# Cross-attention of a decoder layer: last key tile scored first, values spread in one go, value products of two rounds together

## The chip, the cores and the metric

The kernel runs on one core of one Trainium2 chip. The metric is the device time of one execution in microseconds, as the median of several. Engines are named as in the profile: PE is the matrix engine, DVE the vector engine, ACT the scalar engine, POOL the GpSimd engine, and SP the engine that issues the transfers.

## The reference

One decoder layer over 32 batches of 56 tokens, width 256, all in fp32: self-attention, cross-attention over 1500 context rows, and a feed-forward part with low-rank experts, each with a residual and a layer norm. The change touches the cross-attention alone, with x as queries and the same context as keys and values:

```python
scores = jnp.einsum('bhqd,bhkd->bhqk', qh, kh) / math.sqrt(hd)      # 16 heads of 16
qi = jnp.arange(Sq)[:, None] + (Sk - Sq)                            # Sq 56, Sk 1500
ki = jnp.arange(Sk)[None, :]
scores = jnp.where((ki <= qi)[None, None], scores, MASKED_BIAS)     # only the last 55 keys
attn = jax.nn.softmax(scores, axis=-1)
out = jnp.einsum('bhqk,bhkd->bhqd', attn, vh)
x = _layernorm(x + out)
```

## The kernel before, in words

Cross-attention takes about 1,010 us of the span, between two stages that stay as they are. It is a loop of 16 bodies, index `i`; the middle 14 are one hardware loop (`Fori`). A body does two batches, `par` 0 and 1, and a batch takes 12 rounds, `h` 0 to 11. Round h covers a half of the heads `k`, a quarter `rr` (four heads), and a third `g` of the keys: four tiles of 125 keys. So h 0 to 2 are the three thirds for one set of heads, 3 to 5 for the next, and so on. Rounds with g = 2 (h = 2, 5, 8, 11) hold the last keys, in which the mask lies.

Every engine has its own program order, written out by hand, and engines wait for each other by semaphores. PE's order in a round before the change:

- `maxima_scores` (L687) twice: scores [queries x 500 keys] for a batch that is 9 rounds ahead, only to find each row's maximum. They go to a ring of three PSUM banks; a score may start when DVE has read the bank's previous content, three units back (`bank_free`).
- `keys` (L716): the scores of this round, now with keys on the partitions, 4 tiles for 2 pairs of heads. It waits for the exponentials two rounds back, since rounds share two pairs of banks.
- `values` (L746) of round h - 2: 16 products, each seen as two passes, that add probabilities times values into one bank. The weights are `cX`, the context spread out with ones beside it.
- `shift` (L732): adds minus the row maximum to the scores. In rounds with g = 2 it waits for the mask. ACT's `exponentials` (L908) follow.

In two rounds of each batch, h = 4 and h = 10, PE begins with `turn_max` (L696), the transpose of the row maxima found so far. For it DVE makes `nm` (`largest`, L813, in rounds 3 and 9), POOL splits it in two parts (`split`, L601 and L604), and PE then transposes. Everything behind the transpose on PE waits with it.

DVE does `maximum` (L802) for each of the two maxima scores, `mask` (L819, L823) between the two in rounds with g = 2, and in par 0, rounds 6 to 10, the layer norm of the body before, one step behind each maximum; `variance` (L856) comes behind the second maximum of round 8. POOL takes the reciprocal root of it (`deviation`, L619), and spreads the context: `widen` does 6 pieces, each two instructions (L613, L615). For par 1 they stand behind `deviation`, for par 0 of the next body behind `split(i, 3)`, and they wait for the context to be loaded (`load_natural`, L99), which SP issues after the shift of round 11. PE's `values` waits for pieces by `s_cx`.

These lines show how POOL's order is written, which its program alone sets:

```python
widen(i, 1, first_half)
split(i, 2)
widen(i, 1, second_half)
```

Of the kernel before, what the change touches and what calls it, by code (L numbers as in the profile page):

```python
# [13 lines left out]
B, T, D = 32, 56, 256  # L14
# [15 lines left out]
KT = 125  # L30
NT = SK // KT
UN = 500
NU = SK // UN
TU = UN // KT
NP = H // 2
RG = 4
# [480 lines left out]
def cross_attention(nc, a):  # L517

    with ExitStack() as ctx:
# [16 lines left out]
        pT = sb("probsT", [KT, 3, 2, RG * PR])  # L536
# [28 lines left out]
        with nc.Block() as block:  # L565
# [16 lines left out]
            def _(pool):  # L582
# [38 lines left out]
                def body(i, first, last):  # L621
                    first_half, second_half = range(PIECES // 2), range(PIECES // 2, PIECES)
# [4 lines left out]
                    widen(i, 1, first_half)  # L627
                    split(i, 2)
                    widen(i, 1, second_half)
# [4 lines left out]
                    if not last:  # L634
                        pool.wait_ge(s_pv, i * 2 * HR + HR)
                        widen(i + 1, 0, first_half)
                        split(i, 4)
                        widen(i + 1, 0, second_half)
# [17 lines left out]
            def _(pe):  # L656
# [49 lines left out]
                def keys(i, par, h):  # L706

                    k, rr, g = half_round(h)
                    if not (isinstance(i, int) and i == 0 and par == 0 and h < 2):

                        pe.wait_ge(s_ex, i * 2 * HR + par * HR + h - 1)
                    for t in range(4):
                        for j in range(PG):
# [4 lines left out]
                                qbd[rows, par, k, :, :].rearrange("p h n -> p (h n)"), start=(t == 0), stop=False,  # L718
                                skip_group_check=True)
                            if g == NU - 1 and t == 3:  # L720
                                last.then_inc(s_st, 1)

                def shift(i, par, h):
# [4 lines left out]
                    if g == NU - 1:  # L728
                        pe.wait_ge(s_tm, i * 8 + par * 4 + h // NU + 1)
# [6 lines left out]
                def values(i, par, h):  # L736

                    k, rr, g = half_round(h)
                    if h < NU:
# [3 lines left out]
                    for t in range(4):  # L743
                        for c in range(RG):
# [3 lines left out]
                                pT[:, h % 3, c // 2, t * PR + c % 2 * T:t * PR + (c % 2 + 1) * T],  # L748
                                start=(g == 0 and t == 0), stop=(g == NU - 1 and t == 3), skip_group_check=True)
                    last.then_inc(s_pv, 1)  # L750

                def body(i, first, last_body):
                    for par in range(2):
                        for h in range(HR):
                            if h in MU and not (last_body and par == 1 and h == MU[1]):
# [6 lines left out]
                            if par == 0 and h == 0:  # L762
                                if first:
                                    pe.wait_ge(s_sel, 2)
# [818 lines left out]
```

## Time and profile before

| | |
|---|---|
| median of 3 executions | 1816.47 us (1812.13 to 1821.13) |
| the profiled execution, its own time | 1818.34 us |
| its span in the profile | 1816.5 us |
| busy: PE, DVE, ACT, POOL | 78%, 61%, 33%, 27% |
| granted TensorE clock, mean | 0.884 of full |
| cross-attention's first and last exponentials | 239.12 and 1249.38 us |

No engine is busy all the time. The busy shares are means over three unlike stages; the order of events within one body of the loop says more, and the rows below follow one body, the one that begins near 877 us. A timeline row gives the start of the first of xN instructions, the time from there to the end of the last, and in brackets the idle time ahead on its engine with what ended it.

### The profile page before, as it was taken

How to read it: one execution, taken by the hardware profiler on the slowest of the kernel's cores; microseconds unless marked ns; L12 is line 12 of the kernel's file. 1: busy time of each engine (PE TensorE's matmuls, PEld its weight loads, DVE VectorE, ACT ScalarE, POOL GpSimd, SP SyncE). 2: the span in 40 equal slices, each digit the busy share in tenths (PEclk: the TensorE clock that was granted, in tenths of full speed). 3: DMA queues.
4: the chain of work that ended last, by engine and by line, in shares of the span. 5: the costliest groups of instructions: out<-in, count | busy, mean ns of one | idle time of the engine just before them, and what ended most of it. 6: DMA issues, size and time to landing. Idle time of an engine off the chain costs nothing. (4 is left out here: it accounts for less than half of the span.)

```text
span 1816.5 us, 57965 instructions
## 1 busy us (share of the span) xinstructions
PE 1415.5 (78%) x23828; PEld 1013.5 (56%) x23828; DVE 1113.0 (61%) x2487; ACT 608.0 (33%) x949; POOL 491.1 (27%) x922
## 2 busy tenths in 40 slices
PE   5677588887887878788788787887767877877876
PEld 2444366676776667677677666775333534434433
DVE  1777466565565556556556555662487497586585
ACT  1233133333333333333333333333422424224221
POOL 2544222112121121211212112120044254253243
PEclk9777689898998999989899899998878988978987
DMA  7100013332322332333232233223310000000000
GB/s 211 38 0 0 1 49 109 109 99 71 122 87 95 114 93 90 97 110 99 71 122 87 95 114 93 90 79 117 93 35 1 11 0 1 11 0 0 10 1 11
DMA packets 68652, 119.77 MB, mean 66 GB/s; under 512 B 2508, under 2 KB 56908, under 8 KB 68300
## 3 DMA queue, kind: packets, MB, share of 16 engines
q1 hardware_dynamic: 68428, 116.28, 20.1%
q8 instruction: 202, 3.31, 0.8%
q14 instruction: 22, 0.18, 0.0%
HBM read 114.43 MB, written 1.84 MB: 64 GB/s over the span
## 5 line engine op out<-in xcount | busy, mean ns | idle before, releaser
L802 DVE TENSOR_REDUCE mx<-ps 112x1 f32<-112x500 f32 (+1 forms) x768 | 488.9, 653 | 416.0 <-PE ps L687 416.0
L908 ACT ACTIVATE probsT<-ps 125x896 f32<-125x896 f32 x384 | 352.2, 917 | 605.8 <-PE ps L732 602.3
L687 PE MATMUL ps<-ctxT,qbd 32*112 32x500 f32 x1536 | 491.0, 684 | 64.9 <-issue 43.6
L716 PE MATMUL ps<-qbd,ctxT 32*125 32x112 f32 x6144 | 456.1, 290 | 0.5 <-issue 0.5
L716 PEld LDWEIGHTS ps<-qbd,ctxT 32*125 32x125 f32 x6144 | 410.0, 199 | 3.2 <-issue 0.9
L732 PE MATMUL ps<-mT,sel 32*125 32x448 f32 x768 | 187.0, 483 | 77.7 <-DVE ps L823 77.3
L746 PE MATMUL ps<-probsT,ctx_ones 125*32 125x56 f32 x12288 | 242.2, 222 | 0.6 <-ACT probsT L908 0.5
L1231 PE MATMUL ps<-u_stacked,step 128*128 128x448 f32 x384 | 148.3, 476 | 83.0 <-DVE gated L1457 58.5
L746 PEld LDWEIGHTS ps<-probsT,ctx_ones 125*32 125x32 f32 x12288 | 183.0, 114 | 45.7 <-issue 8.0
L1442 DVE TENSOR_TENSOR weighted<-gated,we 128x448 f32<-128x448 f32 x192 | 205.4, 1071 | 0.5 <-PE ps L1214 0.5
L687 PEld LDWEIGHTS ps<-ctxT,qbd 32*112 32x112 f32 x1536 | 148.5, 185 | 98.1 <-issue 52.0
L1321 ACT ACTIVATE silu<-ps 128x448 f32<-128x448 f32 x192 | 103.9, 544 | 295.3 <-PE ps L1231 295.1
L1114 POOL TENSOR_TENSOR acc<-acc,weighted 128x448 f32<-128x448 f32 x144 | 165.6, 1151 | 111.3 <-DVE weighted L1442 111.3
L1231 PEld LDWEIGHTS ps<-u_stacked,step 128*128 128x128 f32 x384 | 71.2, 217 | 166.4 <-ACT silu L1321 92.6
L1457 DVE TENSOR_TENSOR gated<-silu,ps 128x448 f32<-128x448 f32 x192 | 117.6, 612 | 63.1 <-ACT silu L1321 62.0
L732 PEld LDWEIGHTS ps<-mT,sel 32*125 32x125 f32 x768 | 72.8, 186 | 118.5 <-DVE ps L823 96.7
L615 POOL COPY ctx_ones<-ctxN 125x480 f32<-125x480 f32 x192 | 111.9, 583 | 0.0
L1205 PE MATMUL ps<-x2T,w 128*128 128x448 f32 x192 | 103.5, 673 | 5.9 <-ACT silu L1321 5.2
L601 POOL TENSOR_TENSOR nm_split<-nm,unit 112x4 fp32r<-112x4 f32 x64 | 13.2, 206 | 342.5 <-DVE nm L813 342.2
L613 POOL TENSOR_TENSOR ctx_ones<-ctxN,unit 125x32 f32<-125x32 f32 x192 | 45.9, 239 | 159.9 <-DMA ctxN<-in_ctx 149.5
L619 POOL TENSOR_TENSOR rs<-va,mh 128x1 f32<-128x1 f32 x16 | 8.8, 548 | 224.5 <-DVE va L856 224.5
L1205 PEld LDWEIGHTS ps<-x2T,w 128*128 128x128 f32 x192 | 44.6, 239 | 41.8 <-issue 30.6
(143 smaller groups left out, 1340.4 us busy)
## 6 DMA issues: line engine op xcount, KB each, us to landing
ctxT<-in_ctxT SPq DMA_DIRECT2D x64, 750.0 KB, 4.5
ctxN<-in_ctx SPq DMA_DIRECT2D x32, 1500.0 KB
step_raw<-in_b13T SPq DMA_DIRECT2D x4, 768.0 KB, 5.0
acc<-in_b13T SPq DMA_DIRECT2D x4, 768.0 KB, 4.9
xT<-in_xT SPq DMA_DIRECT2D x1, 1792.0 KB, 9.3
X<-in_x SPq DMA_DIRECT2D x2, 896.0 KB
out<-ends SPq DMA_DIRECT2D x32, 56.0 KB
w<-in_w13T SPq DMA_DIRECT2D x1, 1536.0 KB, 8.4
```

The costliest lines, as they stand in the source:

```text
L615: nc.gpsimd.tensor_copy(cX[:, par, t, 1:H, 0:DH], nat[:, par, t, 1:H, :]).then_inc(s_cx, 1)
L687: nc.tensor.matmul(ps[0:PR, bank, 0:UN], qbd[rows, npar, k, :, :].rearrange("p h n -> p (h n)"), cT[rows, npar, k, u * UN:(u + 1) * UN], s ...
L716: last = nc.tensor.matmul(ps[0:KT, 2 * (h % 2) + j, t * PR:(t + 1) * PR], cT[rows, par, k, at:at + KT], qbd[rows, par, k, :, :].rearrange( ...
L732: nc.tensor.matmul(ps[0:KT, 2 * (h % 2) + j, 0:RG * PR], sel[rows, :], mT[rows, k:k + 1, :].to_broadcast([32, RG, PR]), start=False, stop= ...
L746: last = nc.tensor.matmul(ps[32 * c:32 * c + 32, O, (2 * k + rr) * T:(2 * k + rr + 1) * T], w, pT[:, h % 3, c // 2, t * PR + c % 2 * T:t * ...
L802: nc.vector.reduce_max(mx[:, p, u:u + 1], ps[0:PR, bank, 0:free], AX.X).then_inc(s_mx, 1)
L908: nc.scalar.activation(pT[:, h % 3, :, :], ps[0:KT, bank:bank + 2, 0:RG * PR], ACT.Exp).then_inc(s_ex, 1)
L1114: nc.gpsimd.tensor_tensor(acc[0:w, f, :], acc[0:w, f, :], wt[0:w, n % RING, :], ALU.add).then_inc(s_ac, 1)
L1205: nc.tensor.matmul(ps[:, hb(f) + v, 0:CT], w13[:, v, k, f * P:(f + 1) * P], xT[:, k, :, :, 0:T], start=(k == 0), stop=False, skip_group_ch ...
L1231: last = nc.tensor.matmul(ps[:, hb(f) + v, 0:CT], step13[:, v, e, f * P:(f + 1) * P], um[:, v, e, :], start=False, stop=True, skip_group_c ...
L1442: v.tensor_tensor(wt[:, n % RING, :], pg[:, n % 3, :], we[:, FE[n][1], :], ALU.mult).then_inc(s_wg, 1)
L1457: v.tensor_tensor(pg[:, n % 3, :], si[:, n % 2, :], ps[:, hb(f) + 1, 0:CT], ALU.mult).then_inc(s_pg, 1)
```

## The change

Four things change. (1) In rounds with g = 2 the tile with the last keys (tile 3) is scored first, right behind the previous shift; DVE masks it ahead of the round's first maximum, and PE waits for the mask ahead of tiles 0 to 2, no longer ahead of the shift. (2) Value products run only in odd rounds, those of rounds h - 3 and h - 2 back to back; in rounds 5 and 11 they stand between tile 3 and the maxima scores. (3) The probabilities get a fourth buffer. (4) POOL spreads all 6 pieces in one go, and `split` comes behind them.

```diff
-        pT = sb("probsT", [KT, 3, 2, RG * PR])
+        pT = sb("probsT", [KT, 4, 2, RG * PR])
...
-                    widen(i, 1, first_half)
+                    widen(i, 1, range(PIECES))
                     split(i, 2)
-                    widen(i, 1, second_half)
...
                         pool.wait_ge(s_pv, i * 2 * HR + HR)
-                        widen(i + 1, 0, first_half)
+                        widen(i + 1, 0, range(PIECES))
                         split(i, 4)
-                        widen(i + 1, 0, second_half)
...
-                def keys(i, par, h):
+                def keys(i, par, h, tiles):
 
                     k, rr, g = half_round(h)
-                    if not (isinstance(i, int) and i == 0 and par == 0 and h < 2):
+                    last_first = g == NU - 1
+                    if last_first and 0 in tiles:
+
+                        pe.wait_ge(s_tm, i * 8 + par * 4 + h // NU + 1)
+                    elif not (isinstance(i, int) and i == 0 and par == 0 and h < 2):
 
                         pe.wait_ge(s_ex, i * 2 * HR + par * HR + h - 1)
-                    for t in range(4):
+                    for t in tiles:
...
-                    if g == NU - 1:
-                        pe.wait_ge(s_tm, i * 8 + par * 4 + h // NU + 1)
...
+                def attend(i, par, h, first):
+                    if h % 2 == 0:
+                        return
+                    for back in (3, 2):
+                        if h >= back:
+                            values(i, par, h - back)
+                        elif not (first and par == 0):
+                            values(i - 1 + par, 1 - par, HR + h - back)
...
+                            if h % NU == NU - 1:
+                                keys(i, par, h, (3,))
+                                attend(i, par, h, first)
                             if not (last_body and par == 1 and h >= LEAD):
                                 for j in range(PG):
                                     maxima_scores(i, par, h, j, first)
...
-                            keys(i, par, h)
-                            if h >= 2:
-                                values(i, par, h - 2)
-                            elif not (first and par == 0):
-                                values(i - 1 + par, 1 - par, HR + h - 2)
+                            if h % NU == NU - 1:
+                                keys(i, par, h, (0, 1, 2))
+                            else:
+                                keys(i, par, h, (0, 1, 2, 3))
+                                attend(i, par, h, first)
                             shift(i, par, h)
...
+                                if j == 0 and h % NU == NU - 1:
+                                    mask(i, par, h)
                                 if scored:
                                     maximum(i, par, h, j)
                                 if j == 0:
-                                    if h % NU == NU - 1:
-                                        mask(i, par, h)
...
-                        act.wait_ge(s_pv, i * 2 * HR + par * HR + h - 2)
+                        act.wait_ge(s_pv, i * 2 * HR + par * HR + h - 3)
```

On PE, rounds 4 and 5 of par 0 in the loop (behind the transpose) stood so before; L716 are the key tiles, L746 the values, L687 the maxima scores, L732 the shift, and REGISTER_ALU rows set a number to wait for:

```order
L716 MATMUL ps<-qbd,ctxT 125x112 x8
L746 MATMUL ps<-probsT,ctx_ones 32x56 x16
L732 MATMUL ps<-mT,sel 125x448 x2
L687 MATMUL ps<-ctxT,qbd 112x500
L673 REGISTER_ALU
L687 MATMUL ps<-ctxT,qbd 112x500
L711 REGISTER_ALU
L716 MATMUL ps<-qbd,ctxT 125x112 x8
L746 MATMUL ps<-probsT,ctx_ones 32x56 x16
L729 REGISTER_ALU
L732 MATMUL ps<-mT,sel 125x448 x2
```

The same two rounds in the changed kernel (key tiles are L717 here, shift L731, maxima scores L684):

```order
L717 MATMUL ps<-qbd,ctxT 125x112 x8
L731 MATMUL ps<-mT,sel 125x448 x2
L712 REGISTER_ALU
L717 MATMUL ps<-qbd,ctxT 125x112 x2
L740 REGISTER_ALU
L746 MATMUL ps<-probsT,ctx_ones 32x56 x32
L684 MATMUL ps<-ctxT,qbd 112x500
L670 REGISTER_ALU
L684 MATMUL ps<-ctxT,qbd 112x500
L709 REGISTER_ALU
L717 MATMUL ps<-qbd,ctxT 125x112 x6
L731 MATMUL ps<-mT,sel 125x448 x2
```

The even round has lost its values, and the odd round has both blocks ahead of its maxima scores; the wait for the mask moved from ahead of the shift (L729) to ahead of the last six key products (L709).

On POOL, in the loop, the third piece of `widen` and what followed it before (L613 and L615 are one piece, L601 and L604 the split):

```order
L613 TENSOR_TENSOR ctx_ones<-ctxN,unit 125x2x16
L615 COPY ctx_ones<-ctxN 125x2x15x16
L597 REGISTER_ALU
L601 TENSOR_TENSOR nm_split<-nm,unit 112x4
L604 TENSOR_TENSOR nm_split<-nm,nm_split 112x4
L613 TENSOR_TENSOR ctx_ones<-ctxN,unit 125x2x16
L615 COPY ctx_ones<-ctxN 125x2x15x16
```

In the changed kernel, the fourth to sixth piece and what follows:

```order
L613 TENSOR_TENSOR ctx_ones<-ctxN,unit 125x2x16
L615 COPY ctx_ones<-ctxN 125x2x15x16
L613 TENSOR_TENSOR ctx_ones<-ctxN,unit 125x2x16
L615 COPY ctx_ones<-ctxN 125x2x15x16
L613 TENSOR_TENSOR ctx_ones<-ctxN,unit 125x2x16
L615 COPY ctx_ones<-ctxN 125x2x15x16
L597 REGISTER_ALU
L601 TENSOR_TENSOR nm_split<-nm,unit 112x4
L604 TENSOR_TENSOR nm_split<-nm,nm_split 112x4
L629 ISA
L591 ISA
```

Three pieces stood ahead of the split and three behind it; now all six stand ahead, in both batches.

## Rows read from the trace of the kernel before

**Rows 1.** Timeline of ACT: exponentials that open two bodies, and rounds 11 to 17.

```profile
877.51 0.92 ACT L908 ACTIVATE probsT<-ps 125x896 f32<-125x896 f32 x1 [6.48 <-PE ps L732]
...
908.04 0.92 ACT L908 ACTIVATE probsT<-ps 125x896 f32<-125x896 f32 x1 [1.86 <-PE ps L732]
909.94 0.92 ACT L908 ACTIVATE probsT<-ps 125x896 f32<-125x896 f32 x1 [0.98 <-PE ps L732]
...
911.79 0.92 ACT L908 ACTIVATE probsT<-ps 125x896 f32<-125x896 f32 x1
914.24 0.92 ACT L908 ACTIVATE probsT<-ps 125x896 f32<-125x896 f32 x1 [1.53 <-PE ps L732]
916.44 0.92 ACT L908 ACTIVATE probsT<-ps 125x896 f32<-125x896 f32 x1 [1.29 <-PE ps L732]
...
919.02 0.92 ACT L908 ACTIVATE probsT<-ps 125x896 f32<-125x896 f32 x1 [1.51 <-PE ps L732]
921.55 0.92 ACT L908 ACTIVATE probsT<-ps 125x896 f32<-125x896 f32 x1 [1.61 <-PE ps L732]
...
942.01 0.92 ACT L908 ACTIVATE probsT<-ps 125x896 f32<-125x896 f32 x1 [6.07 <-PE ps L732]
```

**Rows 2.** Waits within 358:1136 (twelve bodies): total us, times, longest.

```profile
PE ps L732 <- DVE ps L823: 61.5, 96, 0.7
...
PE ps L696 <- POOL nm_split L604: 29.5, 48, 1.7
```

**Rows 3.** Timeline of PE: the points between which the cycle is measured.

```profile
865.25 0.69 PE L687 MATMUL ps<-ctxT,qbd 32*112 32x500 f32 x2
...
869.50 0.47 PE L732 MATMUL ps<-mT,sel 32*125 32x448 f32 x2 [0.64 <-DVE ps L823]
...
889.05 0.47 PE L732 MATMUL ps<-mT,sel 32*125 32x448 f32 x2 [0.57 <-DVE ps L823]
...
901.45 0.32 PE L696 MATMUL ps<-cst,nm_split 112*128 112x112 f32 x1 [1.70 <-POOL nm_split L604]
901.69 0.78 PE L687 MATMUL ps<-ctxT,qbd 32*112 32x500 f32 x2
...
907.42 0.47 PE L732 MATMUL ps<-mT,sel 32*125 32x448 f32 x2 [0.69 <-DVE ps L823]
...
930.18 0.68 PE L687 MATMUL ps<-ctxT,qbd 32*112 32x500 f32 x2
```

**Rows 4.** Timeline of POOL in the same body.

```profile
898.73 0.24 POOL L613 TENSOR_TENSOR ctx_ones<-ctxN,unit 125x32 f32<-125x32 f32 x1
...
900.90 0.21 POOL L601 TENSOR_TENSOR nm_split<-nm,unit 112x4 fp32r<-112x4 f32 x1
...
926.89 0.24 POOL L613 TENSOR_TENSOR ctx_ones<-ctxN,unit 125x32 f32<-125x32 f32 x1 [10.43 <-DMA ctxN<-in_ctx]
...
929.39 0.20 POOL L601 TENSOR_TENSOR nm_split<-nm,unit 112x4 fp32r<-112x4 f32 x1 [0.29 <-DVE nm L813]
```

**Rows 5.** Timeline of SP: the issue of the context for par 0.

```profile
908.62 0.29 SPq L99 DMA_DIRECT2D ctxN<-in_ctx  x1
```

**Rows 6.** Timeline of DVE: variance, a mask, and a pair of maxima.

```profile
897.98 0.15 DVE L856 TENSOR_SCALAR va<-mv 128x1 f32<-128x1 f32 x1
...
913.18 0.46 DVE L823 COPY_PREDICATED_SCALAR ps<-cst,fill 61x224 f32 x1
...
931.31 1.27 DVE L802 TENSOR_REDUCE mx<-ps 112x1 f32<-112x500 f32 x2 [1.41 <-PE ps L687]
```

**Rows 7.** Timeline of PE: the block of values of an ordinary round.

```profile
910.65 0.60 PE L746 MATMUL ps<-probsT,ctx_ones 125*32 125x56 f32 x32
911.18 0.47 PE L732 MATMUL ps<-mT,sel 32*125 32x448 f32 x2
```

**Rows 8.** Timeline of PE, window 910.71:910.72: the last key pass before it.

```profile
910.45 0.27 PE L716 MATMUL ps<-qbd,ctxT 32*125 32x112 f32 x1
```

**Rows 9.** Timeline of PE, window 911.03:911.19: the last value passes.

```profile
910.82 0.43 PE L746 MATMUL ps<-probsT,ctx_ones 125*32 125x56 f32 x20
```

**Rows 10.** Busy time by stretch; PEclk is the granted clock.

```profile
899.00:906.00 7.00, 5.30 (x107) 4.45 (x95) 2.54 (x6) 1.92 (x3) 4.48 (x13) 0.76 0.01 2
...
920.00:935.00 15.00, 12.77 (x359) 10.67 (x346) 10.51 (x32) 5.66 (x7) 4.78 (x14) 1.00 0.33 90
```

More of the change, by code:

```diff
@@ L621, in body @@
                 def body(i, first, last):
-                    first_half, second_half = range(PIECES // 2), range(PIECES // 2, PIECES)
                     split(i, 1)
@@ L717, in keys @@
                                 ps[0:KT, 2 * (h % 2) + j, t * PR:(t + 1) * PR], cT[rows, par, k, at:at + KT],
-                                qbd[rows, par, k, :, :].rearrange("p h n -> p (h n)"), start=(t == 0), stop=False,
+                                qbd[rows, par, k, :, :].rearrange("p h n -> p (h n)"), start=(t == (3 if last_first else 0)), stop=False,
                                 skip_group_check=True)
-                            if g == NU - 1 and t == 3:
+                            if last_first and t == 3:
                                 last.then_inc(s_st, 1)
@@ L738, in values @@
                     k, rr, g = half_round(h)
+                    pe.wait_ge(s_ex, i * 2 * HR + par * HR + h + 1)
                     if h < NU:
@@ L747, in values @@
                                 ps[32 * c:32 * c + 32, O, (2 * k + rr) * T:(2 * k + rr + 1) * T], w,
-                                pT[:, h % 3, c // 2, t * PR + c % 2 * T:t * PR + (c % 2 + 1) * T],
+                                pT[:, h % 4, c // 2, t * PR + c % 2 * T:t * PR + (c % 2 + 1) * T],
                                 start=(g == 0 and t == 0), stop=(g == NU - 1 and t == 3), skip_group_check=True)
                     last.then_inc(s_pv, 1)
+                def attend(i, par, h, first):
[6 more added lines that the diff above has]
+                            values(i - 1 + par, 1 - par, HR + h - back)
                 def body(i, first, last_body):
@@ L754, in body @@
                         for h in range(HR):
+                            if par == 0 and h == 0 and first:
+                                pe.wait_ge(s_sel, 2)
                             if h in MU and not (last_body and par == 1 and h == MU[1]):
@@ L761, in body @@
                                     maxima_scores(i, par, h, j, first)
-                            if par == 0 and h == 0:
-                                if first:
-                                    pe.wait_ge(s_sel, 2)
-                            keys(i, par, h)
-                            if h >= 2:
-                                values(i, par, h - 2)
-                            elif not (first and par == 0):
-                                values(i - 1 + par, 1 - par, HR + h - 2)
+                            if h % NU == NU - 1:
[3 more added lines that the diff above has]
+                                attend(i, par, h, first)
                             shift(i, par, h)
@@ L903, in exponentials @@
                     act.wait_ge(s_ma, i * 4 * HR + par * 2 * HR + 2 * h + 2)
-                    if not (isinstance(i, int) and i == 0 and par == 0 and h < 3):
-                        act.wait_ge(s_pv, i * 2 * HR + par * HR + h - 2)
+                    if not (isinstance(i, int) and i == 0 and par == 0 and h < 4):
+                        act.wait_ge(s_pv, i * 2 * HR + par * HR + h - 3)
                     bank = 2 * (h % 2)
-                    nc.scalar.activation(pT[:, h % 3, :, :], ps[0:KT, bank:bank + 2, 0:RG * PR],
+                    nc.scalar.activation(pT[:, h % 4, :, :], ps[0:KT, bank:bank + 2, 0:RG * PR],
                                          ACT.Exp).then_inc(s_ex, 1)
```

## Prediction

> **What bounds the kernel now.** The change touches only cross-attention, so I first measured its period. Two exponentials that open bodies are 64.50 us apart [rows 1]. PE does the same 24 rounds in each, yet a round takes 1.85 us at best and 2.45 to 2.58 in others [rows 1]: PE waits. The table of waits gives two reasons that bear on the change: 96 waits for the mask, 0.64 us each, and 48 waits of the transposed row maximum for POOL, 29.5 us in all [rows 2]. The second is uneven. The timeline of PE shows one of 1.70 us at 901.45 [rows 3], twelve of which would be 20 of the 29.5. So I laid the timelines of POOL, SP and DVE beside it.
>
> At 901.45, DVE's variance has ended at 898.13 (897.98 + 0.15) [rows 6]. POOL takes the root, begins to spread the context at 898.73, and splits the maxima at 900.90 after three pieces, 2.17 us later [rows 4]. PE's first score behind the transpose starts 0.79 us after that, at 901.69 [rows 3]. So here the pieces ahead of the split are on the chain that sets the end. In the other batch the pieces start at 926.89, when the load ends for which POOL idled 10.43 us; the split at 929.39 waits a last 0.29 us for DVE [rows 4]. Here the three pieces just fit. SP issued that load at 908.62, behind the shift of round 11 at 907.42 [rows 3, 5], so the first piece comes 19.47 us after that shift, however fast PE is.
>
> I cut one period, from PE's first score behind the transpose of round 10 of par 1 to the next such score, into six stretches [rows 3, 6]:
> - C, 865.25 to the shift of round 11: 4.25 us
> - D, over the loop's branch, to the shift of round 5 of par 0 at 889.05: 19.55
> - E, to the end of the variance at 898.13: 9.08
> - F, to the score at 901.69: 3.56
> - A, to the shift of round 11 of par 0 at 907.42: 5.73
> - B, to the score at 930.18: 22.76
>
> They sum to 64.93 us. F is POOL's alone; B is the load plus POOL, or PE's rounds, whichever is longer.
>
> **The widening in one go: +2.17 and +1.84 us.** In F three more pieces stand ahead of the split, at the pace shown: 2.17 us. F becomes 5.73. In B the six pieces last from 926.89 to 931.23; with the 0.79 us from split to score, the score is due at 932.02 instead of 930.18: +1.84, B = 24.60. PE needs less than that: by the sums below it would be there after some 22.3 us, so whatever PE gains in these rounds is waited away. Behind the late transpose everything on PE is queued: scores, keys, values, the next load's shift. What the three pieces used to hide behind, rounds of PE after the transpose, now hides nothing. The other side of the move, pieces ready sooner, is worth nothing: no wait of PE for them is among the longest.
>
> **The PE order.** First the price of a block of values. The last key pass starts at 910.45 [rows 8], the block at 910.65, the shift at 911.18 [rows 7]. The last 20 value passes start from 910.82 to 911.04 (the group ends 0.43 later, the last pass lasts 0.21) [rows 9], so 32 more passes cost about 0.39 us. Taking a block out of a round saves 0.53 + 0.20, less one slot of a key pair, about 0.11 (eight slots share some 0.85 us): 0.62. Adding one to a round that has one costs 0.39. So two ordinary rounds could go from 3.70 to 3.47 us: 0.23 less for each pair. From below this is bounded by 0 if the switch costs the same in a double block, from above by 0.34.
>
> The Trainium skill (TensorEngine Tiling (Array Packing), Key Properties) states that changing the tiling mode drains the engine, and values use column tiles where keys use row tiles. The trace agrees: 0.20 us in and 0.14 us out, against 0.11 for the next slot. By that rule alone, 192 switches there and back fewer, at about 0.24, would be 46 us less.
>
> Second, what the saving meets. A maxima score may start only when DVE has read the one three units back. From a score to its maximum's start are 1.13 us (930.18 to 931.31) and the maximum takes some 0.65 [rows 3, 6]; with the semaphore a score needs about 1.85 us after the one three units back. That is just an ordinary round's length [rows 1]. An even round now ends at 1.23, so the second score of the odd round waits, and behind it the odd round's keys. The ring takes back part of the gain.
>
> Third, the mask: tile 3's keys start 0.31 us after the shift, their results and DVE's 0.46 us [rows 6] with its small memset and two semaphores end near 1.3. In an even last-key round only the maxima scores stand in between, so PE still waits, but less; in an odd one two value blocks do, and the wait is nearly gone.
>
> Six rounds, taken in turn with these prices, shift to shift, before as in [rows 1], now as estimated: 1.90 to 1.93 (ring behind the late scores of the round before), 1.85 to 2.29 (second block), 2.45 to 2.07 (no values, mask wait 0.5), 2.20 to 2.41, 2.58 to 1.65 (no values, and the transpose's maxima are ready sooner), 2.53 to 2.62 (two blocks ahead of the scores). Sum 13.51 to 12.97: 0.54 us less per six rounds. Bounds: +0.3 (ring costs the whole gain) and -2.0 (it costs nothing and all mask waits go).
>
> Now the other stretches. D has a branch and two rounds at low clock, where I take -0.1, and four rounds of the kind above, worth -1.0: -1.2 us with a little for the block gone at low clock (bounds -2.5 and -0.3). E: round 7's scores wait for the layer norm's divide, so the values that stood in round 6 were free there and now stand behind it in round 7; +0.15 (-0.3 to +0.4). A: the even round 10 has no values, the odd 11 has two blocks and no mask wait: -0.7 (-1.3 to 0).
>
> **The clock.** The stretch with the 1.70 us wait had a mean granted clock of 0.76, that is 2.4 GHz with half of it at 1.2; the one with the other transpose, without such a wait, had 1.00 [rows 10]. The same two rounds cost 5.73 us there (A) and 4.25 here (C): 1.48 us for the low clock. With B's new wait PE idles some 2.3 us ahead of C, longer than 1.70, so the low clock should come there as well. C at full clock would be 3.55; with it up to 5.03. I take 4.60: +0.35.
>
> **Sum.** F +2.17, B +1.84, E +0.15, C +0.35, D -1.20, A -0.70: +2.61 us a period, from 64.9 to 67.5. Fourteen periods: +36.5. The first body has only B's part, the last has no scores in most of par 1 and gains about 2: together -1. The profiled execution took 1818.3 us (1816.5 span and 1.8 around it); +35.5 is 1853.8. That execution was 1.9 us above the median of 1816.47, so I forecast 1852 us. The two POOL terms, +4.0 a period or 56 us, are the surest; the gains of -2 or so are the least sure. The fourth buffer costs nothing (the exponential still waits for values four rounds back, done a round before); a missing one would stall ACT, which idles 0.98 us and more in nearly every round.
>
> **Rivals.**
> - No measurable change. PE's order gains up to its bounds, D -2.5, A -1.3, C -0.7 (no low clock), so -4.5 against +4.0: -0.5 a period, 1810 us; with three quarters of that, about 1825. For it: the waits for the mask are 5 us a period in all. Against it: the ring at 1.85, and 0.5 us of mask wait left in even rounds. Chance 0.17.
> - Faster: the transpose does not wait for the spreading after all, because the first piece starts over 2.2 us earlier relative to the maxima, in both batches. Then +4.0 goes and -1.4 a period stays: 1797 us. Against it: both starts hang on things the change leaves alone, the variance and the load. Decides if the first piece is over 2.2 us ahead of where it was. Chance 0.06. If PE alone set the pace and the drain rule gave its 46 us, it would be 1770; chance 0.02.
> - Slower still: the longer idle times (about 4 us ahead of A, 2.3 ahead of C) bring the low clock for all of both stretches, as behind the loop's branch: 1.5 us more a period, 1873 us. Chance 0.15.
> - The forecast itself, 1838 to 1864 on its own: 0.60.
>
> **How the numbers follow.** Faster or slower by under 0.5% (9 us) is what a measurement of this kernel can hardly tell from none. Faster holds the third case, 0.08; the first rival gives 0.15 to no change and 0.02 above it; the rest is slower, 0.77. The range takes in most of the slower rival and the upper part of the no-change case: 1818 to 1874.
>
> **What would show it.** Right: the split at L601 starts about 4.3 us behind the first piece in both batches; PE's wait ahead of the transpose grows to about 4 us in round 10 of par 0 and 2 or more in par 1; the period is near 67.5 us; waits for the mask in even last-key rounds near 0.5, few in odd ones; scores of odd rounds wait for maxima; granted clock in cross-attention lower. Wrong: the transposes come at most 1 us later than before, or the period shrinks; or the six rounds without POOL's part take under 12.3 us, which would make the ring no bound.

## The result, and the profile after

| | before | changed |
|---|---|---|
| median of 4 executions | 1817.33 us | 1867.45 us |
| lowest to highest | 1812.13 to 1821.13 | 1860.50 to 1870.75 |
| the profiled execution, its own time | 1818.34 us | 1868.67 us |
| its span | 1816.5 us | 1866.8 us |
| granted TensorE clock, mean | 0.884 | 0.857 |

The changed kernel is slower: its time is 1.0273 times that before, with a 95% interval of 1.0233 to 1.0312. The forecast was 1852 us with a range of 1818 to 1874, so the direction and the range held, and the forecast itself was 15 us low.

The page of the changed kernel, span and busy time of the engines:

```profile
span 1866.8 us, 58004 instructions
...
PE 1492.0 (80%) x23828; PEld 1042.9 (56%) x23828; DVE 1112.4 (60%) x2487; ACT 608.1 (33%) x949; POOL 491.9 (26%) x922
```

PE runs the same number of instructions, yet is busy longer: a matmul at the low clock counts for longer (a maxima score took 684 ns in the mean before, 700 after). The windows over the 14 bodies of the hardware loop show both effects. First the kernel before, then the changed one; the columns are start:end and length, busy us of PE, PEld, DVE, ACT and POOL, PE's granted clock, DMA share and GB/s:

```profile
292.00:1195.00 903.00, 741.00 (x18252) 625.37 (x18252) 527.64 (x1499) 328.31 (x420) 171.81 (x518) 0.92 0.31 98
```

```profile
294.00:1246.00 952.00, 814.96 (x18256) 654.50 (x18255) 528.23 (x1498) 328.92 (x420) 171.72 (x518) 0.87 0.29 93
```

The loop takes 49 us more, which is nearly all of the 50.3 us by which the span grew. PE's longest waits in it, changed kernel (total us, times, longest):

```profile
PE ps L693 <- POOL nm_split L604: 57.7, 21, 3.7
PE ps L684 <- issue: 26.2, 10, 3.1
PE ps L717 <- issue: 16.7, 14, 1.8
PE ps L717 <- DVE ps L834: 11.8, 51, 0.3
...
PE ps L684 <- DVE mx L815: 10.3, 16, 2.6
```

Against [rows 2], the wait for the mask fell from 0.64 us to 0.23 (11.8 by 51), and the wait of the transpose for POOL rose to 2.7 us (57.7 by 21) with up to 3.7. It is 3.69 us in round 10 of par 0 in all 14 bodies, and in round 10 of par 1 it comes in six bodies only, with 0.38 to 2.21 us. New is a standstill ahead of the keys (L717) that the profile puts down to nothing but issue.

PE in body 7, the places that answer to [rows 3]: the score behind the transpose of par 1, the shift of round 11, the first score behind the branch, the shift of round 5, the transpose of par 0 with its score, the shift of round 11, and again the transpose of par 1 with what precedes it:

```profile
692.51 1.18 PE L684 MATMUL ps<-ctxT,qbd 32*112 32x500 f32 x2
...
697.42 0.45 PE L731 MATMUL ps<-mT,sel 32*125 32x448 f32 x2
...
700.58 1.28 PE L684 MATMUL ps<-ctxT,qbd 32*112 32x500 f32 x2 [2.70 <-issue]
...
715.56 0.45 PE L731 MATMUL ps<-mT,sel 32*125 32x448 f32 x2
...
730.04 0.31 PE L693 MATMUL ps<-cst,nm_split 112*128 112x112 f32 x1 [3.69 <-POOL nm_split L604]
730.28 0.91 PE L684 MATMUL ps<-ctxT,qbd 32*112 32x500 f32 x2
...
735.01 0.45 PE L731 MATMUL ps<-mT,sel 32*125 32x448 f32 x2
...
755.59 0.58 PE L717 MATMUL ps<-qbd,ctxT 32*125 32x112 f32 x7 [1.03 <-issue]
...
759.82 0.32 PE L693 MATMUL ps<-cst,nm_split 112*128 112x112 f32 x1 [1.17 <-POOL nm_split L604]
760.06 0.68 PE L684 MATMUL ps<-ctxT,qbd 32*112 32x500 f32 x2
```

POOL in the same body, first piece and split of both batches, as in [rows 4]:

```profile
725.15 0.24 POOL L613 TENSOR_TENSOR ctx_ones<-ctxN,unit 125x32 f32<-125x32 f32 x1
...
729.50 0.21 POOL L601 TENSOR_TENSOR nm_split<-nm,unit 112x4 fp32r<-112x4 f32 x1
...
754.92 0.24 POOL L613 TENSOR_TENSOR ctx_ones<-ctxN,unit 125x32 f32<-125x32 f32 x1 [10.45 <-DMA ctxN<-in_ctx]
...
759.27 0.21 POOL L601 TENSOR_TENSOR nm_split<-nm,unit 112x4 fp32r<-112x4 f32 x1
```

The split begins 4.35 us behind the first piece in both batches (729.50 - 725.15, 759.27 - 754.92), where three pieces had taken 2.17 and the other batch 2.50. The load of par 1 again sets the pace: POOL idles 10.45 us for it, and its first piece comes 19.91 us behind the shift at 735.01. So the six stretches can be cut as before. Their means over all 14 periods, cut in the same way for both kernels (the prediction cut one body, so "before" differs a little from it):

| | C | D | E | F | A | B | period |
|---|---|---|---|---|---|---|---|
| before, us | 4.21 | 19.09 | 9.05 | 3.56 | 5.76 | 22.85 | 64.52 |
| changed, us | 4.29 | 18.32 | 9.15 | 5.76 | 4.89 | 25.59 | 68.00 |
| difference | +0.08 | -0.77 | +0.10 | +2.20 | -0.87 | +2.74 | +3.48 |
| forecast | +0.35 | -1.20 | +0.15 | +2.17 | -0.70 | +1.84 | +2.61 |

Fourteen times 3.48 is 48.7 of the 50.3 us by which the span grew. The forecast falls short by 0.87 a period, and B alone is off by 0.90; the other five together are right to 0.03, since their errors cancel (D +0.43, C -0.27, A -0.17).

**Why B is longer.** Over the 14 bodies B is 19.53 (load, against 19.47 in the forecast) + 4.88 (first piece to split, against 4.34) + 1.17 (split to score, against 0.79). In six bodies it is 24.5 to 25.1, as forecast: there PE waits for POOL. In three (1, 2 and 10) it is 27.1 to 27.4, and in five 25.3 to 25.8. In these eight PE does not wait for POOL at the transpose, because it is late itself. In the five it stood still in round 20, and rounds 21 and 22 ran in part at low clock. In the three, low clock in rounds 12 and 13 comes on top. POOL and PE in body 2:

```profile
419.12 0.58 POOL L615 COPY ctx_ones<-ctxN 125x480 f32<-125x480 f32 x1
422.32 0.20 POOL L601 TENSOR_TENSOR nm_split<-nm,unit 112x4 fp32r<-112x4 f32 x1 [2.62 <-DVE nm L824]
```

```profile
419.15 0.58 PE L717 MATMUL ps<-qbd,ctxT 32*125 32x112 f32 x7 [0.69 <-issue]
...
421.60 1.72 PE L746 MATMUL ps<-probsT,ctx_ones 125*32 125x56 f32 x64
423.25 0.52 PE L731 MATMUL ps<-mT,sel 32*125 32x448 f32 x2
423.70 0.32 PE L693 MATMUL ps<-cst,nm_split 112*128 112x112 f32 x1
```

POOL has spread all pieces by 419.70 and then waits 2.62 us for the maxima, which wait for PE's scores. PE stood still at 419.15, the double block behind it took 1.72 us instead of 0.99, and the transpose came straight behind the shift. The windows tell why: rounds 12 and 13 of body 2, the same rounds of body 7, and the stretch ahead of the transpose in body 2.

```profile
397.00:403.50 6.50, 6.50 (x108) 5.24 (x108) 4.13 (x10) 1.83 (x2) 0.70 (x2) 0.54 0.47 153
735.50:740.00 4.50, 4.33 (x110) 3.25 (x112) 3.97 (x10) 1.91 (x3) 0.70 (x2) 1.00 0.57 185
416.00:423.00 7.00, 6.09 (x161) 4.75 (x152) 3.70 (x12) 1.83 (x2) 4.11 (x13) 0.79 0.07 25
```

In body 2 the granted clock was 0.54 in rounds 12 and 13 and 0.79 ahead of the transpose, mixtures of 2.4 and 1.2 GHz; in body 7 rounds 12 and 13 had 1.00. The rounds 12 and 13 of body 2 (counted over the body, 12 being round 0 of par 1) lasted 3.55 and 3.32 us instead of 2.43 and 2.35. Why the low clock lasted into round 13 in just three bodies is not shown.

### The profile page after: what moved, and what is told of

The parts are those of the page before. It is cut to its first block and busy times, and to the rows that moved or that the text cites. A ratio compares the mean times of both kernels' runs of the same rounds, so it can differ in the third digit from the quotient of the medians.

```text
span 1866.8 us, 58004 instructions
## 1 busy us (share of the span) xinstructions
PE 1492.0 (80%) x23828; PEld 1042.9 (56%) x23828; DVE 1112.4 (60%) x2487; ACT 608.1 (33%) x949; POOL 491.9 (26%) x922
## 3 DMA queue, kind: packets, MB, share of 16 engines
HBM read 114.43 MB, written 1.84 MB: 62 GB/s over the span
## 5 line engine op out<-in xcount | busy, mean ns | idle before, releaser
L684 PE MATMUL ps<-ctxT,qbd 32*112 32x500 f32 x1536 | 537.2, 700 | 60.6 <-issue 26.2
L717 PE MATMUL ps<-qbd,ctxT 32*125 32x112 f32 x6144 | 509.9, 304 | 31.2 <-issue 16.7
L717 PEld LDWEIGHTS ps<-qbd,ctxT 32*125 32x125 f32 x6144 | 445.1, 208 | 84.1 <-DVE ps L834 63.4
L684 PEld LDWEIGHTS ps<-ctxT,qbd 32*112 32x112 f32 x1536 | 164.5, 189 | 136.7 <-DVE mx L815 46.5
L746 PE MATMUL ps<-probsT,ctx_ones 125*32 125x56 f32 x12288 | 222.4, 234 | 0.6 <-ACT probsT L919 0.6
L746 PEld LDWEIGHTS ps<-probsT,ctx_ones 125*32 125x32 f32 x12288 | 192.1, 124 | 29.9 <-issue 13.9
L731 PE MATMUL ps<-mT,sel 32*125 32x448 f32 x768 | 192.2, 489 | 0.0
L615 POOL COPY ctx_ones<-ctxN 125x480 f32<-125x480 f32 x192 | 111.8, 582 | 0.0
L601 POOL TENSOR_TENSOR nm_split<-nm,unit 112x4 fp32r<-112x4 f32 x64 | 13.1, 205 | 349.7 <-DVE nm L824 349.7
L731 PEld LDWEIGHTS ps<-mT,sel 32*125 32x125 f32 x768 | 81.8, 202 | 11.4 <-issue 0.4
L613 POOL TENSOR_TENSOR ctx_ones<-ctxN,unit 125x32 f32<-125x32 f32 x192 | 45.8, 239 | 145.6 <-DMA ctxN<-in_ctx 137.2
L693 PE MATMUL ps<-cst,nm_split 112*128 112x112 f32 x64 | 21.4, 335 | 67.4 <-POOL nm_split L604 64.9
L591 POOL TENSOR_TENSOR qbd<-X1T,cst 128x112 f32<-128x112 f32 x64 | 22.4, 372 | 176.9 <-PE ps L731 176.8
```

The source lines that it names most:

```text
L684: nc.tensor.matmul(ps[0:PR, bank, 0:UN], qbd[rows, npar, k, :, :].rearrange("p h n -> p (h n)"), cT[rows, npar, k, u * UN:(u + 1) * UN], s ...
L717: last = nc.tensor.matmul(ps[0:KT, 2 * (h % 2) + j, t * PR:(t + 1) * PR], cT[rows, par, k, at:at + KT], qbd[rows, par, k, :, :].rearrange( ...
L731: nc.tensor.matmul(ps[0:KT, 2 * (h % 2) + j, 0:RG * PR], sel[rows, :], mT[rows, k:k + 1, :].to_broadcast([32, RG, PR]), start=False, stop= ...
L746: last = nc.tensor.matmul(ps[32 * c:32 * c + 32, O, (2 * k + rr) * T:(2 * k + rr + 1) * T], w, pT[:, h % 4, c // 2, t * PR + c % 2 * T:t * ...
```

## The experiments

The theory of the prediction, P: three more pieces of spreading lie on the chain ahead of both transposes and cost some 4 us a period, and PE's new order by itself gains about half as much, limited by the ring of three PSUM banks. The rivals: the loss lies in PE's new order, or in the low clock and PE's standstills that the new waits bring. Each label names its kernel. Stretches are means over the 14 periods, in us:

| | C | D | E | F | A | B | period | PE clock in the loop |
|---|---|---|---|---|---|---|---|---|
| before | 4.21 | 19.09 | 9.05 | 3.56 | 5.76 | 22.85 | 64.52 | 0.92 |
| changed | 4.29 | 18.32 | 9.15 | 5.76 | 4.89 | 25.59 | 68.00 | 0.87 |
| e1 | 3.84 | 18.08 | 9.00 | 3.56 | 4.22 | 24.18 | 62.87 | 0.92 |
| e2 | 5.18 | 19.22 | 9.05 | 5.87 | 6.27 | 24.78 | 70.38 | 0.89 |
| e3 | 4.04 | 20.44 | 11.18 | 3.61 | 5.07 | 25.20 | 69.54 | 0.84 |
| e4 | 4.09 | 17.67 | 9.92 | 3.61 | 5.85 | 30.61 | 71.75 | 0.82 |
| e5 | 3.83 | 18.64 | 9.03 | 2.11 | 3.94 | 24.53 | 62.09 | 0.90 |
| e6 | 4.21 | 18.73 | 9.06 | 2.11 | 4.24 | 22.75 | 61.09 | 0.95 |
| e7 | 3.51 | 17.21 | 8.21 | 2.39 | 3.47 | 23.90 | 58.69 | 0.92 |
| e9 | 3.62 | 20.30 | 9.03 | 2.11 | 3.94 | 22.75 | 61.75 | 0.93 |
| e10 | 3.98 | 20.63 | 9.23 | 5.85 | 5.39 | 24.81 | 69.90 | 0.86 |
| e11 | 3.62 | 20.92 | 9.11 | 5.73 | 3.94 | 24.66 | 67.99 | 0.90 |

### The halves of the change: e1 and e2

The changed kernel with POOL's old order (both places alike):

```diff
-                    widen(i, 1, range(PIECES))
+                    widen(i, 1, range(PIECES // 2))
                     split(i, 2)
+                    widen(i, 1, range(PIECES // 2, PIECES))
```

> The changed kernel with POOL's three pieces ahead of and behind the split again, as before; PE's and DVE's new order and the fourth buffer stay. Theory P (POOL's order makes the loss, PE's order gains): stretch F falls back to 3.56 us and B to about 22.9, C often at full clock with 3.6, D stays near 18.3 and A near 4.7; period 62 us, time 1778 to 1800 us, so 1 to 2% faster than the kernel before. Rival Q (PE's own order makes the loss, by the ring of maxima and the double blocks): the time stays above 1840 us.

Measured: 1796.6 us against 1819.2 before, ratio 0.9893 [0.9825, 0.9961], so a gain of 7 to 32 us; F is back at 3.56. The reverse, the kernel before with all six pieces ahead of the split:

```diff
-                    widen(i, 1, first_half)
+                    widen(i, 1, range(PIECES))
                     split(i, 2)
-                    widen(i, 1, second_half)
```

> The kernel before with all six pieces ahead of the split, nothing else. Theory P: F 5.73 us, B 24.6, and a low clock in C as well, so C 5.2; period about 69.8 us, time 1870 to 1895 us, slower than the whole change since PE's gains are missing. Rival Q: under 1840 us, since POOL has time to spare.

Measured: 1904.8 us, ratio 1.0500 [1.0446, 1.0554], a little above what was expected. F and B grow by 2.31 and 1.93, and C and A by 0.97 and 0.51, though not an instruction in them changed. PE's longest wait in e2:

```profile
PE ps L694 <- POOL nm_split L604: 92.0, 55, 3.9
```

So the loss is POOL's order, +86 us alone, and PE's order gains some 23 us alone. Together they make +50 and not +63: the two are not independent, and what of the 13 us is waiting that overlaps was not separated.

### The halves of PE's order: e3 and e4

Both keep POOL's old order. In e3 values run in pairs, but tile 3 is not scored first, and the mask stands between the maxima as before:

```diff
-                            if h % NU == NU - 1:
-                                keys(i, par, h, (3,))
-                                attend(i, par, h, first)
...
+                            keys(i, par, h, (0, 1, 2, 3))
+                            attend(i, par, h, first)
```

> Values in pairs in odd rounds and four probability buffers, but key tiles in the old order, the mask between the two maxima, POOL as before. Theory P: the even round behind the transpose loses its values (2.6 to about 1.7 us), ordinary pairs gain nothing because the second score of the odd round waits for DVE (1.90 + 1.85 become about 3.8 in sum), last-key rounds stay at 2.52; period -0.8 to -1.6 us, time 1795 to 1806 us. If switching between row and column tiles were what counts (rival S), ordinary pairs fall by 0.24 us each to 3.5 and the time below 1785 us.

Measured: 1883.6 us, ratio 1.0354 [1.0310, 1.0398]. The expectation missed by some 80 us. In e4 tile 3 is scored first, but every round does one block of values, in last-key rounds between tile 3 and the scores:

```diff
-                    if h % 2 == 0:
-                        return
-                    for back in (3, 2):
+                    for back in (2,):
```

> Last key tile first and mask ahead of the maximum, values of one round in every round (in last-key rounds behind tile 3, elsewhere where they were), POOL as before. Theory P: last-key rounds 2.52 to about 2.15 us each, some of it lost again in the round behind, whose second score waits for a later maximum; period -0.4 to -1.4 us, time 1798 to 1811 us. If the mask wait of 0.64 us were gone in all eight rounds (rival S'): -5 us a period where POOL does not bind, under 1780 us.

Measured: 1917.1 us, ratio 1.0530 [1.0486, 1.0573]. This missed by over 100 us. Either half alone loses 64 to 98 us; both together gain 23. Most of both losses is low clock. The bodies of e3 differ: bodies 5, 7 and 13 take 63.2 to 63.6 us, which is less than the 64.5 of before and as expected, while bodies 3, 8 and 10 take 75.8 to 76.3. Rounds 3 to 7 of body 10, then the same rounds of body 13:

```profile
928.00:948.00 20.00, 18.64 (x311) 15.29 (x309) 8.55 (x24) 4.74 (x6) 0.42 (x2) 0.54 0.19 60
1138.00:1151.00 13.00, 11.47 (x289) 9.33 (x293) 7.69 (x22) 4.74 (x6) 0.41 (x2) 1.00 0.35 115
```

The same rounds take some 20 us at a granted clock of 0.54 and some 13 at 1.00. What makes the clock fall in one body and not in the other is not shown. The rounds themselves change less. An ordinary odd round of e3 (scores, keys, values of two rounds):

```profile
624.64 0.45 PE L731 MATMUL ps<-mT,sel 32*125 32x448 f32 x2
624.97 1.18 PE L686 MATMUL ps<-ctxT,qbd 32*112 32x500 f32 x2
625.57 0.68 PE L715 MATMUL ps<-qbd,ctxT 32*125 32x112 f32 x7
626.62 0.99 PE L746 MATMUL ps<-probsT,ctx_ones 125*32 125x56 f32 x64
627.55 0.47 PE L731 MATMUL ps<-mT,sel 32*125 32x448 f32 x2
```

The round takes 2.91 us. The last keys and the double block stand behind the second score; that this score is late because it waits for its bank is an inference, as no wait row shows it. In the even last-key round behind it, where no block of values is left, the mask is waited for 1.2 us instead of 0.64, but half as often, so that the sum is no larger than before (65.8 against 70.9 us in the loop):

```profile
PE ps L731 <- DVE ps L828: 65.8, 56, 1.2
```

The round behind a last-key round in e4 (PE, then DVE):

```profile
627.31 0.45 PE L733 MATMUL ps<-mT,sel 32*125 32x448 f32 x2
627.60 1.66 PE L686 MATMUL ps<-ctxT,qbd 32*112 32x500 f32 x3
...
630.27 0.47 PE L733 MATMUL ps<-mT,sel 32*125 32x448 f32 x2
```

```profile
627.66 0.62 DVE L813 TENSOR_REDUCE mx<-ps 112x1 f32<-112x445 f32 x1 [1.07 <-PE ps L686]
```

The last-key rounds fell to 2.05 us as hoped, but their scores now stand behind the values, so DVE idles 1.07 us for them, starts late, and the next round's scores wait for DVE: 2.96 us instead of 2.12 (630.27 - 627.31). Most of e4's loss is then the clock: B is 24.8 us in bodies 12 and 14, where it is low in the first round alone, and 30.6 in the mean. In B it was low for long stretches, although PE was never idle in this one:

```profile
549.00:568.00 19.00, 19.00 (x267) 14.78 (x267) 8.06 (x23) 4.74 (x6) 2.62 (x8) 0.50 0.28 97
```

A granted clock of 0.50 of 2.4 GHz is 1.2 GHz for all 19 us. The rounds in it take 3.25 to 4.71 us. In sum 358 us of e4's 14 bodies ran at 1.2 GHz, 304 of e3's, and 137 of the kernel before.

### The split ahead of all pieces: e5 and e6

If the chain is what costs, the split should stand ahead of every piece. In e5 this is done to the changed kernel, in e6 to the kernel before (both places):

```diff
-                    widen(i, 1, range(PIECES))
                     split(i, 2)
+                    widen(i, 1, range(PIECES))
```

> The changed kernel with the split ahead of all six pieces in both batches: POOL's pieces are still done in one go, but nothing stands behind them. Theory P (the pieces ahead of the split are the loss): the transpose of round 10 no longer waits for POOL, E + F fall from 14.7 to about 11.0 us and A to 3.7 at full clock; B is set by PE's rounds, 22.6 to 24. Period near 60 us, time 1750 to 1778 us. Rival Q' (the spreading in one go costs by itself, since PE waits for pieces or POOL for loads): not under 1800 us.

> The kernel before with the split ahead of all six pieces, PE's and DVE's order as before. Theory P: E + F from 12.6 to 11.1 us, A from 5.8 to 4.3 as the low clock behind the wait goes, B as it was, 22.8: period 61.7 us, time 1770 to 1785 us. If it comes out equal to the same edit on the changed kernel, PE's new order is worth nothing once POOL is out of the way; theory P expects it 8 to 25 us slower than that.

Measured: e5 1785.2 us, ratio 0.9825 [0.9794, 0.9857], 7 us above its expectation; e6 1766.3 us, ratio 0.9710 [0.9688, 0.9732]. e6 beats every complete kernel here, and both that were given. POOL's split and PE's transpose in e6, round 10 of par 0:

```profile
683.86 0.21 POOL L601 TENSOR_TENSOR nm_split<-nm,unit 112x4 fp32r<-112x4 f32 x1 [0.69 <-PE ps L744]
```

```profile
684.41 0.32 PE L694 MATMUL ps<-cst,nm_split 112*128 112x112 f32 x1 [0.24 <-POOL nm_split L604]
```

PE waits 0.24 us there where it waited 1.70 [rows 3], F is 2.11 instead of 3.56, and A falls by another 1.52 (5.76 to 4.24) because the low clock behind the wait is gone: 78.5 us at 1.2 GHz in the loop instead of 136.5. But e6 was expected to be slower than e5, and it is 19 us faster. With POOL off the chain, PE's new order costs 19 us, while with POOL's old order, which leaves POOL on the chain, it gains some 23: that part of P fell. The stretch that does it is B, 24.53 against 22.75, and the place is a standstill in round 20 of e5, ahead of the keys:

```profile
PE ps L684 <- issue: 33.3, 13, 2.9
PE ps L717 <- issue: 15.6, 11, 1.9
```

The round at which PE stands still is followed by rounds at low clock: rounds 20 and 21 last 3.45 and 3.68 us at the median, where rounds 14 and 15, which hold the same work, last 2.05 and 2.19. Three bodies of e5 (5, 11 and 14) have no such standstill. Their B is 22.0, below the 22.75 of e6, and their periods are 59.0, 59.1 and 60.4 us, against 61.1 in e6. So what makes B longer is not the order of PE's work by itself, but the standstill that this program has. e1 has it too, in 12 of 14 bodies; B is 22.4 and 22.5 in the two without.

### Is it the ring? e7 and e8

> As the run with the split first on the changed kernel, but each maximum reads only the first half of its score's columns; the other half is left out of the row maximum. DVE's maximum falls from 0.65 to about 0.39 us, PE's work is unchanged. Ring theory (the second score of an odd round waits for DVE's first maximum of the round before): an even ordinary round and the odd one behind it fall from 4.2 to 4.3 us together to 3.6 to 3.8, the round behind an odd last-key round loses its delay, and the time falls by a further 20 us or more. If double blocks or tile switches set these rounds, they stay within 0.1 us.

```diff
-                    ps[0:PR, bank, 0:free]
+                    ps[0:PR, bank, 0:free // 2]
```

The kernel leaves half of each score out of the row maximum. Measured, in two executions: 1722.4 us, ratio 0.9468 [0.9438, 0.9497], 63 us less than e5. DVE's time does set PE's, but not as expected: the ordinary pair of rounds 18 and 19 stayed (4.32 us in e5, 4.37 here). By what was said beforehand, the ring is then not what sets such a pair; whether the double block or something else does was not separated. What shrank are the odd last-key rounds (2.66 to 2.20), the rounds behind a transpose (1.80 to 1.58 in round 4) and E, which holds DVE's layer norm (9.03 to 8.21).

> As the run with the split first on the changed kernel, but in rounds 5 and 11 the two maxima scores stand ahead of the double block of values, not behind it. Ring theory: their maxima end about 1 us sooner, so the even round behind starts its keys sooner (2.4 to about 1.9 us where it ran at full clock), while rounds 5 and 11 grow from 2.66 to about 3.0, since scores and keys no longer run side by side: -0.2 to +0.6 us a period, within 10 us of that run. If the late scores were no burden: slower by 10 us or more.

Measured: executions from 1775.84 to 1856.82 us, whose granted clocks go from 0.891 to 0.842. Its executions disagree too widely for a verdict, and nothing is concluded from e8.

### Where PE stands still: e9 and e10

In e9 (on e5) and e10 (on the changed kernel) 256 waits that are long met stand ahead of PE's loop. They run once, ahead of the loop, and move the loop's code to another address:

```diff
+                for _ in range(256):
+                    pe.wait_ge(s_one, 3)
                 with pe.Fori(1, N_BODIES - 1) as i:
```

> As the run with the split first on the changed kernel, with 256 waits for a count long reached (128 instructions) put ahead of PE's loop, which only move the loop's code in memory; they cost a few us once. In that run PE stood still about 1.3 us in round 20 of 11 of 14 bodies with nothing to wait for but its code, and the one body free of it and of low clock took 58.9 us against 61.5 with PE's old order. Code theory: the place of the loop in memory decides; the standstill leaves round 20 or goes, the low clock behind it too, period 59 to 60.5 us, time 1745 to 1775 us. Rival (it hangs on the transfers under way in round 20, wherever the code lies): it stays in round 20 and the time stays within 8 us of 1785.

> The changed kernel itself with the same 128 instructions ahead of PE's loop. If what B lost beyond the forecast (25.3 to 25.6 us against 24.60) is PE's standstill for code in round 20 with the low clock behind it, B falls to 24.6 to 24.9 and the time by 5 to 15 us, to 1852 to 1862. If the standstill stays in round 20, B and the time stay as they were, 1860 to 1875.

Measured: e9 1788.2 us, ratio 0.9868 [0.9811, 0.9924], spread over 1771.4 to 1803.8; e10 1897.0 us, ratio 1.0422 [1.0380, 1.0464]. PE's waits of e9:

```profile
PE ps L684 <- issue: 62.6, 14, 13.5
PE ps L717 <- issue: 0.5, 2, 0.3
```

The longest of these, 13.5 us, comes once, at the entry of the loop, in e9 and then in e10:

```profile
301.93 1.17 PE L684 MATMUL ps<-ctxT,qbd 32*112 32x500 f32 x1 [13.49 <-issue]
```

```profile
310.28 1.28 PE L684 MATMUL ps<-ctxT,qbd 32*112 32x500 f32 x2 [12.36 <-issue]
```

e5 and the changed kernel have no such gap there, so the 256 waits themselves cost some 13 and 12 us, not the few that were expected, and D of the first body holds them. The standstill at the keys has gone (15.6 us to 0.5) and that behind the branch has grown, from 2.7 us to 3.8 a time. B in e9 is 22.75, that of e6, so e5's long B was the standstill with its low clock. In e10 B came to 24.81, near the 24.60 that the forecast had without that standstill. D took part of it back: over bodies 2 to 14 it went from 18.99 to 19.71 in e9 and from 18.64 to 20.12 in e10. Without the waits' own time e9 would be near 1775 us by estimate, 10 us under e5, which is less than its own executions differ, and still above the 1766 of e6. That PE's order would pay with the split first is therefore not shown for the whole kernel. In e10 the time rose by 30 us where a fall was expected, and the waits are 12 of these. So the place of the standstill follows the place of the code, while the net worth of moving it is not settled.

### What the low clock costs: e11

The changed kernel with spare products in PE's wait ahead of the transposes of round 10, so that PE is busy until POOL is done:

```diff
+                                if h == MU[1]:
+                                    for _ in range(11 if par == 0 else 6):
+                                        nc.tensor.matmul(ps[:, O, 256:384], C("ident"), C("ident"), start=False,
+                                                         stop=False, skip_group_check=True)
```

> The changed kernel with spare matrix products put ahead of the transpose of rounds 10, where PE waits for POOL: 11 products of 128 columns in par 0 and 6 in par 1, written to unused columns of the values' bank and read by nobody. POOL's order and waits stay, F stays 5.7 and the load in B too. Clock theory (part of the loss is the low clock that follows PE's idle time): A falls from 4.7 to 5.2 us to about 3.7, C to 3.6, the bodies with B of 27 us go; B 24.7; period 65 to 66.5 us, time 1825 to 1850 us, so that the rest of the loss is the wait itself. Rival (the low clock costs nothing, since PE waits anyway): within 6 us of 1867, or slower by the products' own time.

Measured: 1848.4 us, ratio 1.0148 [1.0110, 1.0187] (its profiled execution took 1867.8, the fastest 1843.8). The changed kernel had 1867.5, so the median is 19 us lower, while the execution that the trace shows gained nothing. Its waits:

```profile
PE ps L684 <- issue: 46.8, 13, 4.1
PE ps L693 <- POOL nm_split L604: 23.7, 25, 1.3
```

A fell from 4.89 to 3.94 and C from 4.29 to 3.62, those of full clock, in all 14 bodies; in the traced execution all of it came back as low clock in D (20.92). A alone is worth 13 us (0.95 by 14). The spare products also moved the loop's code, and the standstill in round 20 is gone here too. How much of the 19 us is low clock behind the wait, and how much is that standstill, was not separated. F (5.73) and the load with its pieces in B stay, and they are the wait itself.

## Why the prediction was right, and where it was not

- **The two POOL terms, +2.17 and +1.84.** Right in place and mechanism: the split is 4.35 us behind the first piece in both batches, F grew by 2.20, and e2 alone gives +2.31 and +1.93. e1 takes them away, and the time with them.
- **B, the term that was mis-sized.** +1.84 was forecast, +2.74 came. The sum took PE to be at the transpose after 22.3 us in every body, some 2.3 us ahead of POOL. It was in body 5 alone, where it waits 2.21 us:

```profile
626.22 0.31 PE L693 MATMUL ps<-cst,nm_split 112*128 112x112 f32 x1 [2.21 <-POOL nm_split L604]
```

  In the 13 others PE stood still in round 20, for 0.69 to 1.81 us; in five of them POOL was still later, and in eight B was set by PE and not by load and pieces, in three of these with rounds 12 and 13 largely at 1.2 GHz. The sum had no term for either. The difference of 0.9 by 14 bodies is 12.6 of the 15 us by which the forecast is low. e10 shows it from the other side: with the standstill moved away, PE waits for POOL in every body but one, and B is 24.81.
- **D, -1.20 against -0.77.** The four rounds 2 to 5 were to give -1.0. At the median of the bodies they gave -1.2 (9.87 to 8.70 us), but in four bodies the low clock reached rounds 2 and 3, and the mean gain is 0.4. The other 0.4 is luck: the standstill behind the branch, 43.6 us in total before (13 times), was 26.2 (10 times), which is 1.2 a period that no term forecast, and round 1, longer by a block of values and at a lower clock, took most of it back. About as much, 16 us, is new in round 20.
- **The six rounds.** Estimated 12.97 us, 13.39 at the median of the bodies, against 13.5 before. Round 12 took 2.43 and not 1.93: its scores wait for maxima of the late scores ahead of them, as estimated, but longer, because round 11 ran at low clock. Where it ran at full clock, round 12 took 1.65 (e1, e11), and the six rounds 12.74 and 12.86. Round 13 took 2.35 (2.29 estimated), 14 2.05 (2.07), 15 2.19 (2.41), 16 1.71 (1.65), 17 2.66 (2.62). A gain of 0.54 was claimed and 0.1 was there; 0.65 to 0.77 is there without POOL's wait and the low clock behind it. The prediction took the ring to set the ordinary pairs; e7 does not bear that out.
- **The price of a double block.** Right. In the changed kernel 64 passes start at 738.86, and the shift follows 0.93 us later:

```profile
738.86 0.99 PE L746 MATMUL ps<-probsT,ctx_ones 125*32 125x56 f32 x64
739.79 0.47 PE L731 MATMUL ps<-mT,sel 32*125 32x448 f32 x2
```

  A single block had 0.53 from start to shift, so the second costs 0.40 (0.39 estimated). The mode switch that the Trainium skill names (TensorEngine Tiling (Array Packing), Key Properties) is thus paid once for two blocks. But by that rule alone there were 46 us to win, and e1, which has all of that saving, gained 23.
- **The mask.** Even last-key rounds kept 0.22 us and not 0.5, odd ones none:

```profile
741.16 0.91 PE L717 MATMUL ps<-qbd,ctxT 32*125 32x112 f32 x12 [0.22 <-DVE ps L834]
```

- **A and C.** A came at 4.89 (5.03 forecast), C at 4.29 (4.60). The low clock behind the wait ahead of A is there: e11 removes it, and A becomes 3.94. The step to C is the weak one. It had PE idle for 2.3 us ahead of C in every body, which held in one, and C was long in eight bodies, in four of them with no wait for POOL ahead of it. There the low clock came behind the standstill in round 20. So C's number is near for another reason than the stated one. e2, where PE waits 2.2 us ahead of C in the mean, has C at 5.18, which bears the step out for that kernel. The slower rival (1873) wanted it for all of both stretches. It came for part, and 1867 lies between that and the forecast.
- **The other rivals.** No change and faster needed the transposes to come at most 1 us later or PE's order to gain 4.5 us a period; it gains 1.65 (e1, 64.52 to 62.87).

## What to carry to other kernels

Where an engine's queue holds a short instruction that another engine waits for and long work that nobody waits for yet, put the short one first: one line moved in each batch won 2.9% here, more than everything PE's reordering did. An order that frees one engine must be costed against the ring and the engine behind it. Halves of it may each lose where both together gain, and here most of what they lost was clock. Count a wait ahead of a matrix engine at more than its length, since what follows it can run at half clock.

## What was not expected of the hardware

- PE stands still for up to 3.7 us once in nearly every body behind the loop's branch (43.6 us in 13 times before), and the changed code has a second such place ahead of round 20's keys, in 13 of 14 bodies, 0.69 to 1.81 us. It went when 256 waits stood ahead of the loop (e9, e10) or spare products in it (e11). That PE waits for code there is an inference; no row shows what it waits for.
- A busy PE can stay at low clock: in e4 it was busy for 19.00 of 19.00 us at a granted clock of 0.50. In e3 the same code took 63.2 us in one body and 76.3 in another.
- Moving low clock out of one stretch brought it into another in e9, e10 and e11 (D over bodies 2 to 14 up by 0.7, 1.5 and 2.9 us). What decides where it falls stays open.
